# Zero-padded keys for the score matmuls, evictions on two engines, and kernel matmuls in four column tiles

### Which function is being tuned?

```
q = rope(rms_norm(x @ w_q));  k = rope(rms_norm(x @ w_k))        # 16 and 4 heads of 8
scores = einsum('bqhd,bkhd->bhqk', q, repeat(k, 4)) / sqrt(8)
scores = tanh(scores / 50) * 50                                   # causal, then softmax, @ v, @ w_o
...
# s4d, a convolution over 512 positions with a kernel made from 64 states for each of 128 channels
K = 2 * einsum('dn,dnl->dl', dC, exp(dtA[:, :, None] * arange(L))).real
y = irfft(rfft(x, n=2L) * rfft(K, n=2L))[:L] + x * D_skip
```

### Which lines change?

Scores: `kT` gets a second plane. The keys of the first head of a pair lie in partitions 0 to 63 of plane 0, those of the second in partitions 64 to 127 of plane 1, and the other halves are set to zero once. A score matmul reads all 128 partitions of `qT` and of one plane. Evictions: of the six transposed bank-fulls of a sequence, ScalarE evicts numbers 0, 2 and 4, VectorE 1, 3 and 5; a bank-full of keys is now two copies of 64 partitions. The semaphore `s_free` becomes one for each bank. Kernel: the roles of `pv` and `uf` in the taps matmuls are exchanged, channels are taken in four groups, and each group writes its own 32 output partitions, 8 matmuls for each; `kij` lies on 128 partitions and is stored by four DMAs. `taps` stand at place 17 instead of 15 of each quarter.

```diff
-    *[(0, *divmod(n + 8 * q, NF), name, q + (name == "args")) for q in range(D // JM)
-      for n, name in ((13, "powers"), (15, "taps"), (17, "args"))],
+    *[((n + 8 * q) // (NPAIR * NF), (n + 8 * q) // NF % NPAIR, (n + 8 * q) % NF, name, q + (name == "args"))
+      for q in range(D // JM) for n, name in ((13, "powers"), (17, "taps"), (17, "args"))],
...
-            kij = tb("kij", [IM, JM, D])
+            kij = tb("kij", [P, IM, DG])
...
-        kT = sb("kT", [P, NKV, SEQ], BF16)
+        kT = sb("kT", [P, 2, NKV, SEQ], BF16)
...
-            load(kernel_dram.rearrange("(i j) d -> i (j d)", i=IM), kij.rearrange("i j d -> i (j d)"), kij_sent)
-            sp.wait_ge(kij_sent, 16)
+            for c in range(CG):
+                load(kernel_dram.rearrange("(i j) (c t) -> c j i t", i=IM, c=CG)[c], kij[JM * c:JM * (c + 1), :, :], kij_sent)
+            sp.wait_ge(kij_sent, 16 * CG)
...
                 pe.wait_ge(pro_sb, 7 + q)
-                for h in range(2):
-                    for d in range(16):
-                        last = mm(taps_ps[h][0:IM, JM * d:JM * (d + 1)], uf[:, 16 * h + d, :], pv[:, 16 * h + d, :],
+                for t in range(DQ):
+                    for c in range(CG):
+                        last = mm(taps_ps[q % 2][JM * c:JM * (c + 1), IM * t:IM * (t + 1)], pv[:, DQ * c + t, :], uf[:, DQ * c + t, :],
                                   start=True, stop=True)
...
-                    last = mm(bank[:, c:c + w], kT[64 * r:64 * r + 64, p // 2, P * j:P * (j + 1)],
-                              qT[64 * r:64 * r + 64, p, P * j:SEQ], start=True, stop=True)
+                    last = mm(bank[:, c:c + w], kT[:, r, p // 2, P * j:P * (j + 1)], qT[:, p, P * j:SEQ], start=True, stop=True)
...
             def first(b):
-                for n in range(6):
+                if b == 0:
+                    act.wait_ge(k_zeroed, 1)
+                for n in (0, 2, 4):
                     k = fill_index(b, "qT", n=n)
                     act.wait_ge(s_full, k + 1)
-                    dst = qT[:, 2 * n:2 * n + 2, :] if n < 4 else kT[:, 2 * (n - 4):2 * (n - 4) + 2, :]
-                    f(dst.rearrange("p a q -> p (a q)"), ring_s[k % 2][:, :].bitcast(BF16), ACT.Copy).then_inc(s_free, 1)
+                    bank = ring_s[k % 2][:, :].bitcast(BF16)
+                    if n < 4:
+                        f(qT[:, 2 * n:2 * n + 2, :].rearrange("p a q -> p (a q)"), bank, ACT.Copy).then_inc(s_free[k % 2], 1)
+                    else:
+                        f(kT[0:64, 0, 0:2, :].rearrange("p a q -> p (a q)"), bank[0:64, :], ACT.Copy)
+                        f(kT[64:P, 1, 0:2, :].rearrange("p a q -> p (a q)"), bank[64:P, :], ACT.Copy).then_inc(s_free[k % 2], 1)
...
-            def evacuate(q, h):
-
-                d0 = JM * q + 16 * h
-                return ts(kij[:, :, d0:d0 + 16].rearrange("i j d -> i d j"),
-                          taps_ps[h][0:IM, :].rearrange("i (d j) -> i d j", j=JM), 2.0, None, ALU.mult)
...
+            def evacuate(q):
+
+                return ts(kij[:, :, DQ * q:DQ * (q + 1)].rearrange("j i t -> j t i"),
+                          taps_ps[q % 2][:, 0:DQ * IM].rearrange("j (t i) -> j t i", i=IM), 2.0, None, ALU.mult)
...
+            def first(b):
+                if b == 0:
+                    dve.wait_ge(k_zeroed, 1)
+                for n in (1, 3, 5):
+                    k = fill_index(b, "qT", n=n)
+                    dve.wait_ge(s_full, k + 1)
+                    bank = ring_s[k % 2][:, :].bitcast(BF16)
+                    if n < 4:
+                        v.tensor_copy(qT[:, 2 * n:2 * n + 2, :].rearrange("p a q -> p (a q)"), bank).then_inc(s_free[k % 2], 1)
+                    else:
+                        op(v.tensor_copy(kT[0:64, 0, 2:4, :].rearrange("p a q -> p (a q)"), bank[0:64, :]))
+                        v.tensor_copy(kT[64:P, 1, 2:4, :].rearrange("p a q -> p (a q)"), bank[64:P, :]).then_inc(s_free[k % 2], 1)
```

More of the change, by code:

```diff
@@ L43 @@
 JM, IM = 32, SEQ // 32
+CG = 4
+DG, DQ = D // CG, D // CG // (D // JM)
 MAGIC = 12582912.0
@@ L383, in build @@
         s_full = sem("s_full")
-        s_free = sem("s_free")
+        s_free = [sem(f"s_free{n}") for n in range(2)]
         u_full = sem("u_full")
@@ L391, in build @@
         masked = sem("masked")
+        k_zeroed = sem("k_zeroed")
         pv_done = sem("pv_done")
@@ L417, in build, with freed @@
         pool_step = sem("pool_step")
+        def freed(k):
+            return s_free[k % 2], k // 2 + 1
         x_dram = t["x"]
@@ L564, in s_fill @@
                 if k >= 2:
-                    pe.wait_ge(s_free, k - 1)
+                    pe.wait_ge(s_free[k % 2], k // 2)
                 return ring_s[k % 2]
@@ L632, in qkv_step @@
             def qkv_step(b):
-                pe.wait_ge(s_free, fill_index(b, "xT", n=1) + 1)
+                for n in range(2):
+                    pe.wait_ge(*freed(fill_index(b, "xT", n=n)))
                 for n in range(2):
@@ L657, in first @@
                     last.then_inc(s_full, 1)
-                pe.wait_ge(s_free, fill_index(b, "qT", n=5) + 1)
+                for n in (4, 5):
+                    pe.wait_ge(*freed(fill_index(b, "qT", n=n)))
             def fill(b, p, n):
@@ L847, in up @@
                 if s == 0:
-                    pe.wait_ge(s_free, fill_index(B - 1, "sc", NPAIR - 1, NF - 1) + 1)
+                    for n in (NF - 2, NF - 1):
+                        pe.wait_ge(*freed(fill_index(B - 1, "sc", NPAIR - 1, n)))
                     pe.wait_ge(ld_sh, 16 * 2 * NSH)
@@ L947, in xT_step @@
                         act.wait_ge(proj_ps, b - 1)
-                    f(xT[:, 2 * P * n:2 * P * (n + 1)], ring_s[k % 2][:, 0:2 * P], ACT.Copy).then_inc(s_free, 1)
+                    f(xT[:, 2 * P * n:2 * P * (n + 1)], ring_s[k % 2][:, 0:2 * P], ACT.Copy).then_inc(s_free[k % 2], 1)
             def qkv_step(b):
@@ L955, in qkv_step @@
                         act.wait_ge(v_ready, b)
-                    f(qkv[:, 2 * n:2 * n + 2, :].rearrange("p j c -> p (j c)"), ring_s[k % 2][:, 0:2 * QKV], ACT.Copy).then_inc(s_free, 1)
+                    f(qkv[:, 2 * n:2 * n + 2, :].rearrange("p j c -> p (j c)"), ring_s[k % 2][:, 0:2 * QKV], ACT.Copy).then_inc(s_free[k % 2], 1)
             def first(b):
-                for n in range(6):
+                if b == 0:
+                    act.wait_ge(k_zeroed, 1)
+                for n in (0, 2, 4):
                     k = fill_index(b, "qT", n=n)
                     act.wait_ge(s_full, k + 1)
-                    dst = qT[:, 2 * n:2 * n + 2, :] if n < 4 else kT[:, 2 * (n - 4):2 * (n - 4) + 2, :]
-                    f(dst.rearrange("p a q -> p (a q)"), ring_s[k % 2][:, :].bitcast(BF16), ACT.Copy).then_inc(s_free, 1)
+                    bank = ring_s[k % 2][:, :].bitcast(BF16)
[4 more added lines that the diff above has]
+                        f(kT[64:P, 1, 0:2, :].rearrange("p a q -> p (a q)"), bank[64:P, :], ACT.Copy).then_inc(s_free[k % 2], 1)
             def fill(b, p, n):
@@ L971, in fill @@
                 f(probs[:, pair % PAIRS_HELD, BASE[n]:BASE[n] + WIDTH[n]], ring_s[k % 2][:, 0:WIDTH[n]], ACT.Tanh,
-                  scale=1.0 / (CAP * float(np.sqrt(np.float32(HD))))).then_inc(s_free, 1)
+                  scale=1.0 / (CAP * float(np.sqrt(np.float32(HD))))).then_inc(s_free[k % 2], 1)
             def close(i, p):
                 if i < B:
-                    act.wait_ge(s_free, fill_index(i, "sc", p, NF - 1) + 1)
+                    for n in (NF - 2, NF - 1):
+                        act.wait_ge(*freed(fill_index(i, "sc", p, n)))
                     f(probs[:, (i * NPAIR + p) % PAIRS_HELD, :], probs[:, (i * NPAIR + p) % PAIRS_HELD, :], ACT.Exp, scale=CAP).then_inc(exp_done, 1)
@@ L1088, in exponents @@
                 for x, a, m in ((pr, pk[:, 0, :], JM), (ue, pk32[:, 0, :], IM)):
-                    last = g.tensor_tensor(x[:, :, :], a[:, JM * q:JM * (q + 1)].unsqueeze(2).broadcast_to([P, JM, m]),
-                                           index[:, 0:m].unsqueeze(1).broadcast_to([P, JM, m]), ALU.mult)
+                    last = g.tensor_tensor(x[:, :, :].rearrange("p (c t) m -> p c t m", c=CG),
+                                           a.rearrange("p (c t) -> p c t", c=CG)[:, :, DQ * q:DQ * (q + 1)].unsqueeze(3).broadcast_to([P, CG, DQ, m]),
+                                           index[:, 0:m].unsqueeze(1).unsqueeze(1).broadcast_to([P, CG, DQ, m]), ALU.mult)
                 last.then_inc(exponents_ready, 1)
@@ L1348, in bc, with ct @@
             def bc(x, q, m):
-                return x[:, JM * q:JM * (q + 1)].unsqueeze(2).broadcast_to([P, JM, m])
+                return x.rearrange("p (c t) -> p c t", c=CG)[:, :, DQ * q:DQ * (q + 1)].unsqueeze(3).broadcast_to([P, CG, DQ, m])
             def ix(m):
-                return index[:, 0:m].unsqueeze(1).broadcast_to([P, JM, m])
-            def evacuate(q, h):
-                d0 = JM * q + 16 * h
```

(25 more changed lines are left out.)

### What did one profiled run look like?

The page is one execution under the profiler, slowest core; times in us unless marked ns, Lnnn a source line. Parts: engine busy times, 40 slices in busy tenths (PEclk is TensorE's granted clock), DMA queues, the critical chain, the costliest instruction groups (busy, mean ns, idle before and its releaser), DMA issues.

```text
span 728.6 us, 9523 instructions
## 1 busy us (share of the span) xinstructions
PE 505.4 (69%) x3361; PEld 340.4 (47%) x3361; DVE 330.2 (45%) x991; ACT 336.8 (46%) x565; POOL 248.7 (34%) x298
## 2 busy tenths in 40 slices
PE   2543453469668886888839888399696869686960
PEld 2222332236326552265413566176595566476960
DVE  3868647903464254654551457122643333024214
ACT  1086784576654665765547514134133434233430
POOL 2203224511342035441341324722335344513441
PEclk8575665669678795998868999789988989978895
DMA  4500000187301000000000020263216222276642
GB/s 110 182 1 0 1 1 0 15 164 120 125 1 60 0 15 1 0 1 1 1 0 1 1 58 15 64 238 99 66 44 218 66 72 92 82 254 205 214 152 85
DMA packets 37632, 51.52 MB, mean 71 GB/s; under 512 B 6465, under 2 KB 26722, under 8 KB 37570
## 3 DMA queue, kind: packets, MB, share of 16 engines
q1 hardware_dynamic: 35090, 45.78, 22.0%
q0 software_dynamic: 2496, 5.15, 2.0%
HBM read 41.25 MB, written 13.86 MB: 76 GB/s over the span
## 4 chain that ended last, share of the span: by engine, by line
PE 44%; DVE 20%; POOL 11%; ACT 9%; issue 6%; SPq 5%; DMA 4%; POOLq 0%; DVEq 0%; ACTq 0%
PE bank_o L682 5%; PE ring_s L862 5%; SPq L430 5%; PE bank_d L771 4%; POOL expert_rows L1170 4%; PE ring_s L666 4%; PE bank_o L892 3%; PE ring_u L758 3%; PE ring_u L750 2%; PE bank_r L560 2%; ACT probs L971 2%; PE bank_o L878 2%; POOL rstd L1083 2%; PE bank_m L560 2%; ACT probs L977 2%
## 5 line engine op out<-in xcount | busy, mean ns | idle before, releaser
L971 ACT ACTIVATE probs<-ring_s 128x512 f32<-128x512 f32 (+1 forms) x192 | 94.8, 523 | 101.2 <-PE ring_s L666 100.1
L1120 POOL TENSOR_SCALAR_AFFINE_SELECT probs<-probs 128x256 f32<-128x256 f32 (+1 forms) x96 | 50.6, 558 | 171.7 <-ACT probs L977 171.7
L666 PE MATMUL ring_s<-qT,kT 64*128 64x256 bf16 (+3 forms) x256 | 66.9, 347 | 51.8 <-ACT probs L971 39.6
L1026 ACT ACTIVATE g_ring<-ring_s,w_blk 128x128 f32<-128x128 f32 x184 | 52.3, 369 | 67.0 <-PE ring_s L862 67.0
L1181 POOL DMA_INDIRECT token_pairs<-y_blk,x_blk x46 | 45.5, 989 | 102.6 <-DVE y_blk L1693 100.2
L977 ACT ACTIVATE probs<-probs 128x2560 f32<-128x2560 f32 x32 | 74.8, 2336 | 0.9
L666 PEld LDWEIGHTS ring_s<-qT,kT 64*128 64x128 bf16 x256 | 17.3, 96 | 104.6 <-ACT probs L971 64.4
L862 PE MATMUL ring_s<-xT_blk,w_blk 128*128 128x128 f32 x368 | 53.7, 293 | 12.4 <-DVE xT_blk L1686 7.7
L682 PE MATMUL bank_o<-probs,vv 128*32 128x128 f32 (+3 forms) x512 | 56.7, 603 | 3.7 <-POOL probs L1120 3.7
L862 PEld LDWEIGHTS ring_s<-xT_blk,w_blk 128*128 128x128 f32 x368 | 48.9, 207 | 16.0 <-issue 12.7
L1083 POOL TENSOR_TENSOR rstd<-var_eps,neg_half 128x4 f32<-128x4 f32 x24 | 24.8, 1034 | 87.3 <-DVE var_eps L1415 87.3
(11 more groups left out here) (353 smaller groups left out, 991.6 us busy)
## 6 DMA issues: line engine op xcount, KB each, us to landing
w_blk<-expert_pack SPq DMA_DIRECT2D x46, 514.0 KB, 4.8
expert_pack<-in_L_ffn_W SPq DMA_DIRECT2D x16, 256.0 KB, 10.1
expert_rows<-blank SPq DMA_DIRECT2D x6, 520.0 KB, 3.5
x_blk<-expert_rows SPq DMA_DIRECT2D x10, 260.0 KB, 4.1
y_pair<-token_pairs SPq DMA_DIRECT2D x4, 512.0 KB, 4.5
x_in<-in_x SPq DMA_DIRECT2D x4, 256.0 KB, 2.9
cosm<-in_c_cos SPq DMA_DIRECT2D x1, 1024.0 KB, 5.7
sin_fwd<-in_c_sin_fwd SPq DMA_DIRECT2D x1, 1024.0 KB, 8.4
```

The costliest lines, as they stand in the source:

```text
L666: last = mm(bank[:, c:c + w], kT[64 * r:64 * r + 64, p // 2, P * j:P * (j + 1)], qT[64 * r:64 * r + 64, p, P * j:SEQ], start=True, stop=True)
L971: f(probs[:, pair % PAIRS_HELD, BASE[n]:BASE[n] + WIDTH[n]], ring_s[k % 2][:, 0:WIDTH[n]], ACT.Tanh, scale=1.0 / (CAP * float(np.sqrt(np.f ...
L1026: last = f(g_ring[:, s % RING, P * n:P * (n + 1)], ring_s[s % 2][:, P * n:P * (n + 1)], ACT.Gelu, bias=w_blk[:, k % SLOTS, HID + n:HID + n ...
L1120: last = g.affine_select(out=v, in_=v, compare_op=ALU.is_ge, fill=0.0, base=0, pattern=[[0, v.shape[1]], [1, P]], channel_multiplier=-1)
```

### How long did it take before?

| | |
|---|---|
| the profiled execution's own time | 730.76 us |
| its span | 728.6 us |
| TensorE matmuls busy | 505.4 us (69%) |
| ScalarE busy | 336.8 us (46%) |
| VectorE busy | 330.2 us (45%) |
| GpSimd busy | 248.7 us (34%) |
| granted TensorE clock, mean | 0.81 of full speed |
| chain that ended last | PE 44%, DVE 20%, POOL 11%, ACT 9% |

### What did the forecast say?

TensorE was taken as the busiest engine from 230 to 380 us, with scores passing through two banks between it and ScalarE, each waiting for the other. Terms 4 + 6 + 5 = 15 us gave 715 us, range 700 to 729.

### What happened to the run time?

The edit saved 2.9% of the run time.

The changed kernel takes 710.55 us (median of 10 runs, 708.33 to 716.2) against 732.8 us for the kernel before in its 10 runs: a ratio of 0.9714, 95% interval 0.9677 to 0.9752, or 2.9% faster, about 21 us. The ratio leaves out one run of the kernel before, 822.41 us, which was in the chip's slower state. The profiled execution took 709.29 us.

A forecast was written before the change was run, and what follows sets the result against it.

The forecast's parts named there:

- the scores by way of a higher granted clock: Score matmuls over 128 rows: a higher granted clock, given one chance in two, so counted as 4 us.
- the evictions: Copies of the transposes, split between ScalarE and VectorE: 1.5 us less, four times, 6 us, if VectorE is free.
- the kernel part: Making the convolution kernel: 2 to 3 us per quarter, 10 us, of which 5 us survive.
- the one on scores: Score matmuls on TensorE: contracting over 128 rows streams the same columns, so their 66.9 us stay at an equal clock.
- The store in 128-byte pieces: The convolution kernel's store, 3.82 us before, becomes four with 128-byte pieces, estimated to cost 5 us more.
- lost at x_in: The chain runs through the kernel's store and SyncE's later issues to x_in, landing at 187 us; 5 us survive.
- The matmuls themselves: Kernel matmuls: 3.8 us per quarter before; half the columns in four tiles may take 1.8 us.
- VectorE's copies to `kij`: In making the convolution kernel, these copies get shorter on more partitions; no separate size given.
- The wait before them: Taps two places later: ScalarE can work while TensorE would idle, 33.1 us of idling in all.

### Why was the prediction right in its total and wrong in two of its terms?

The prediction was 715 us (700 to 729), with one chance in two of more than 2% faster; measured were 710.55 us, 2.9% faster. The sum was 4 us from the scores by way of a higher granted clock, 6 us from the evictions and 5 us from making the convolution kernel (the kernel part). The 4 us were the author's estimate: no run shows that the padded rows raise the granted clock, and what the runs showed of the scores in its place is a place 0.31 us shorter at full granted clock (1.10 instead of 1.41 us) and 11.3 us in all. Only the last was about right, and the largest cause was not among the terms. That the total came within 5 us is partly luck: the scores gave 7 us or more beyond their term, and the evictions fell short of theirs by about as much against the kernel before.

The main cause: TensorE no longer changes between 64-row and 128-row matmuls. Before, the 192 score fills had 64 rows; some followed one another, and in the trace TensorE went 106 times from full-height matmuls to such fills and back, 79 of them behind 190 us, where it is the busiest engine. At full granted clock one place of the program (a 512-column fill and four fp32 convolution matmuls) took 1.41 us; with the padded keys it takes 1.10 us, although the records of the fill are no shorter. With nothing but the score matmuls put back at 64 rows the kernel took 721.82 us, 11.3 of the about 21 us that were gained. Of that run's loss, 5.2 us lie between the transposes of sequence 3 and the last score fill (93.5 against 88.3 us), at a granted clock of 0.84 against 0.83. An added matmul of 8 columns ahead of each fill cost 9.1 us more with 64 rows (718.62 us) than with 128 rows (709.55 us), at nearly the same granted clock (0.86 and 0.87); 6.9 us of it show in the two traces behind the transposes of sequence 2, in stretches whose clocks differ by 0.01 at most. So it is the change of height that costs, not the streaming. The traces show the weight loads of the next matmul starting 0.32 us after the fill with 64 rows, and right behind its start with 128.

The failed step is the one on scores: "contracting over 128 rows streams the same columns, so at an equal clock their 66.9 us stay". The first half was true (a 512-column fill took 0.38 us over 128 rows and 0.39 us over 64), and the records even rose to 72.8 us in sum. The error was to price an instruction by its own duration alone and to leave out what it does to its neighbours. The timeline before the change had it in plain sight: the convolution group behind a 64-row fill took 1.09 us from its first record to the next fill, where eight records at their usual spacing of 0.11 us need 0.89 us, and the weight loads behind the fill began after 0.23 us of idle time with "issue" as the reason.

The clock as the mechanism of the scores: the granted clock between 190 us and the last score fill is 0.86 after the change and 0.82 with the scores back at 64 rows, but it is 0.86 too in the run with the added 64-row matmul, which lost 9.1 us against its control. So the clock isn't needed for the gain. Whether a part of the 11 us comes with it stays open: no run moved the clock alone. Between the transposes of sequences 2 and 3, where the two kernels differ most (90.3 us at 0.83 with 64 rows, 80.3 us at 0.94 changed), the clock also varies among kernels with padded keys: with all copies on ScalarE it was 0.86 there and the stretch took 84.7 us, some 2.5 us of them for its eight copies on ScalarE at the start (8.2 against 5.7 us). So the trace of the changed kernel may overstate what the height gives in that stretch.

The evictions, split between ScalarE and VectorE, were to give 1.5 us per sequence and gave nothing against the kernel before. From ScalarE's first copy of queries to the first score fill it took 5.6 to 6.3 us before and 5.7 to 7.0 us after. Two things ate the gain. The padded planes need two copies of 64 partitions for each bank of keys, and such a copy takes ScalarE 1.02 us, as long as one of all 128. And there are two banks only: a fill has to wait for the copy two before it, and in sequence 0 TensorE waited 1.4 us for VectorE, which was busy with other work. What the split does is pay for the padding: with all eight copies on ScalarE the stretch took 7.9 to 8.2 us. In time that was 712.51 us against 710.55 us, a difference inside the noise.

The kernel part was right in size: 10 us forecast at its source, 5 us to survive. With it undone the program took 717.0 us, so it is worth 6.5 us; in the changed kernel the convolution kernel was ready in DRAM 8.0 us earlier than before. Two steps of the way were off, in opposite directions. The store in 128-byte pieces was expected to cost 5 us more, the author's estimate, which no trace showed; from first issue to last landing it took 3.45 us (136.50 to 139.95) instead of 3.83 us. And some of the gain was lost at x_in, the load of sequence 2's input, for another reason than forecast: SyncE's queue moved 8.0 us earlier, but TensorE earlier still, and its wait for x_in grew from 3.0 to 6.0 us. The matmuls themselves fell from 3.4 to 3.6 us per quarter to 1.05 us, better than the 1.8 us forecast: 64 records of 16 columns in four column tiles overlap, 0.21 us each and one started every 0.016 us, where before 64 records of 32 columns took 0.24 us each and started 0.05 to 0.06 us apart. How much the tiles give of that, and how much the halved columns, was not tried apart. VectorE's copies to `kij` took 0.37 us per quarter, one over 128 partitions, instead of two over 16 of 1.02 and 1.04 us. The wait before them fell from 33.1 to 3.7 us; two more places of other work now stand ahead of them, which is the likely reason, but the place alone was not tried.

The parts undone one at a time give 11.3, 6.5 and 2 us, together 19.8 us, against a measured gain of some 21 us. That they add up is no close check: the changed kernel was timed at another time than these runs, and taken from the ratios to the kernel before the parts are 14.7, 11.0 and 4.5 us. Their order is the same. In the trace the last score matmul is 23.6 us earlier; 2.0 us of that are given back by the first scatter of expert rows after it (21.6 us earlier), and from there to the end little changes (21.1 us).

### What carries over to other kernels?

Where short matmuls of a smaller height stand between full-height ones, try filling them with zeros to the same height: here it cost no streaming time (0.38 us for a 512-column fill instead of 0.39 us), and each pair of changes cost 0.3 us. The price is in making the operand: here two more copies of about 1 us per sequence. Count the changes of height, not the matmuls: 192 fills made 106 pairs. Here it paid where TensorE is the engine that the others wait for (5.2 us between the transposes of sequence 3 and the last fill); in sequence 0, where TensorE mostly waited, padded scores brought the next sequence's transposes only 0.8 us forward (139.0 against 139.8 us). To see such a cost, compare the start-to-start times of a group of matmuls with different neighbours, and look whether the weight loads start ahead of their matmuls.

When evictions are split over two engines, count copies, not bytes: here halves of the partitions cost a whole copy each, 1.02 us on ScalarE and 0.69 us on VectorE.

### What did the runs show of the hardware that was not expected?

- A change from 128 to 64 rows and back costs TensorE 0.31 us in all at full granted clock (1.41 against 1.10 us per place): about 0.1 us before the 64-row matmul, 0.1 us behind it, and 0.1 us behind the first full-height one. With an 8-column matmul the pair costs 0.18 us more than the same matmul at full height (1.32 against 1.14 us).
- An 8-column matmul of full height ahead of each of 192 fills cost nothing clear of the noise (709.55 against 710.55 us) and some 0.03 us each in the timeline.
- 32 fp32 matmuls of 16 columns in four column tiles took 1.05 us; 32 of 32 columns in one tile 3.4 to 3.6 us, at granted clocks of 0.50 and of 0.55 to 0.50.
- Four stores of 64 KB in 128-byte pieces from 128 partitions took 3.45 us together, no longer than one of 256 KB from 16 partitions (3.83 us).
- A bfloat16 copy of 1,024 elements per partition from PSUM took VectorE 0.69 us and ScalarE 1.02 us, over 64 partitions as over 128.
